# Pairwise bilinear products: a loop over four tiles, and the loads of x moved into the stores' queue

## The chip, the cores and the metric

The kernel runs on one core of a Trainium2 chip. The time is that of the device for one launch, in microseconds (us), from the median of several launches. Five engines work side by side, each on its own list of instructions: PE (matrix products), DVE, ACT and POOL (elementwise), and SP, which here only issues transfers. Transfers are carried by 16 DMA engines. A transfer issued by SP or ACT is cut into 16 parts, one for each DMA engine, and its semaphore is complete when the last of the 16 parts has landed.

## The reference

x has the shape (4096, 24, 64): 4096 rows of 24 fields with 64 numbers each. For each of the 276 pairs of fields i < j there is a 64x64 matrix W, and the output has the shape (4096, 276, 64).

```python
i_idx, j_idx = pairs of itertools.combinations(range(24), 2)
y = jnp.einsum('bpe,pef->bpf', x[:, i_idx, :], W) * x[:, j_idx, :]
```

All is float32. The output has 289 MB, x 25 MB and W 4.5 MB.

## The kernel before, in words

The rows are cut into 32 tiles of 128. W lies in SBUF throughout, two fields (a couple, m) on the two halves of the partitions. For a tile, PE transposes the 12 couples of x in four groups of three into PSUM (`transposes`, L251), and ACT copies them to `xt_sb` (`evacuate`, L194). PE then multiplies the transposed couple by the columns of W of its pairs (`multiply`, L262), into one of four PSUM buffers `unit`. For the pairs whose first field is 0 to 13, DVE multiplies the result in PSUM by x_j into a staging buffer `out_sb` (L337). For fields 14 to 22, ACT copies the result into `pool_sb` (L218) and POOL multiplies it there by x_j (L242). The order of these units in a tile is the list `UNITS`; transposes of the next tile stand between the units of this one.

SP stores a tile in four transfers: three chunks of `out_sb` (2752, 2240 and 2400 KB) and one of `pool_sb` (1440 KB). `out_sb` has five buffers (`OUT_SLOTS = 5`), taken in turn by the three chunks of each tile, and `pool_sb` has two (`POOL_SLOTS = 2`), taken in turn by the tiles. Before DVE writes into an `out_sb` it waits for the store that last read it, and before ACT writes the first part of a `pool_sb` it waits for the store two tiles back:

```python
act.wait_ge(pool_stored[tile % POOL_SLOTS], 16 * (tile // POOL_SLOTS))
...
dve.wait_ge(stored[g % OUT_SLOTS], stored_before(g))
```

x has four buffers. SP loads tiles 0 (in two parts, one by ACT) to 3 among the loads of W at the start. From then on ACT loads x: ahead of tile t it waits until DVE and POOL have finished tile t - 1 (`scaled`, `pooled`), and issues the load of tile t + 3 (768 KB, L189) in its own queue. The profile calls SP's queue q1 and ACT's q10. Instructions are themselves fetched by DMA, in queues q8 and q14.

Each engine's program is written out for all 32 tiles by Python's `for` in `all_tiles`, and every wait is on a constant.

Of the kernel before, what the change touches and what calls it, by code (L numbers as in the profile page):

```python
# [8 lines left out]
X_BUFFERS = 4  # L9
UNIT_BUFFERS = 4  # L10
# [14 lines left out]
def pairwise_bilinear(nc, x, w, out):  # L25
# [77 lines left out]
    with ExitStack() as ctx:  # L103
# [44 lines left out]
        def stores_of(g):  # L148

            return 2 if g < len(CHUNKS) else 1  # L150

        def stored_before(g):

            return 16 * sum(stores_of(k) for k in range(g % OUT_SLOTS, g, OUT_SLOTS))

        @block.sync
        def _(sp):
            cut = X0_FIELDS * E
            sp.dma_start(x_sb[0][:, cut:], x_tiles[0, :, cut:]).then_inc(x_loaded[0], 16)  # L159
            for n, (a, b) in enumerate(zip(W_CUTS, W_CUTS[1:])):  # L160
                sp.dma_start(w_sb[:, a:b], w[:, a:b]).then_inc(w_loaded[n], 16)  # L161
                if W_CUTS[n + 1] == W_FIRST[2]:
                    sp.dma_start(x_sb[1][:], x_tiles[1]).then_inc(x_loaded[1], 16)
            for t in range(2, X_BUFFERS):
                sp.dma_start(x_sb[t][:], x_tiles[t]).then_inc(x_loaded[t], 16)

            def store(tile, buf, loads, first, left):
                for n, fields in enumerate(CHUNKS):
                    slot = (tile * len(CHUNKS) + n) % OUT_SLOTS
                    for i0, i1 in FIRST_CHUNKS[n] if first else [fields]:  # L170
# [9 lines left out]
            all_tiles(store)  # L180
            for n in range(OUT_SLOTS):
                sp.wait_ge(stored[n], stored_before((TILES * len(CHUNKS) - 1 - n) // OUT_SLOTS * OUT_SLOTS + OUT_SLOTS + n))
            for n in range(POOL_SLOTS):
                sp.wait_ge(pool_stored[n], 16 * ((TILES - 1 - n) // POOL_SLOTS + 1))

        @block.scalar
        def _(act):
            def load_x(tile, buf):
                act.dma_start(x_sb[buf][:], x_tiles[tile]).then_inc(x_loaded[buf], 16)  # L189
# [7 lines left out]
            def tile_program(tile, buf, loads, first, left):  # L197
                if first:
                    cut = X0_FIELDS * E
                    act.dma_start(x_sb[0][:, 0:cut], x_tiles[0, :, 0:cut]).then_inc(x_first, 16)  # L200
                    for k in range(TRANSPOSES):
                        evacuate(0, k, 0, k)
                elif left >= AHEAD_LOADS:

                    act.wait_ge(scaled, tile * SCALED)
                    act.wait_ge(pooled, tile * POOLED)
                    load_x(tile + AHEAD_LOADS, (buf + AHEAD_LOADS) % X_BUFFERS)
                for at, (kind, k) in enumerate(UNITS):
                    s = at % UNIT_BUFFERS
                    if kind == "pool":  # L210
                        act.wait_ge(pool_ready, tile * POOLS + k + 1)
                        if k == 0 and tile >= POOL_SLOTS:

                            act.wait_ge(pool_stored[tile % POOL_SLOTS], 16 * (tile // POOL_SLOTS))  # L214
                        for u, h, i, j0, jn in pool_pieces:
                            if u == k:
                                o = (pairs(POOL_CHUNK[0], i) + j0) * E
                                nc.scalar.copy(pool_sb[tile % POOL_SLOTS][:, o:o + jn * E],  # L218
                                               unit_ps[s][:, h, 0:jn * E]).then_inc(staged, 1)
                    elif kind == "transpose" and left:  # L220
                        evacuate(tile + 1, k, (buf + 1) % 2, s)

            all_tiles(tile_program)

        @block.gpsimd
        def _(pool):
# [4 lines left out]

            def tile_program(tile, buf, loads, first, left):
                if first:
                    pool.wait_ge(x_first, 16)
                pool.wait_ge(x_loaded[buf], 16 * loads)
                for n, (u, h, i, j0, jn) in enumerate(pool_pieces):
                    pool.wait_ge(staged, tile * POOLED + n + 1)
                    o = (pairs(POOL_CHUNK[0], i) + j0) * E
                    xj = (i + 1 + j0) * E

                    here = pool_sb[tile % POOL_SLOTS][:, o:o + jn * E]
                    nc.gpsimd.tensor_tensor(here, here, x_sb[buf][:, xj:xj + jn * E], ALU.mult).then_inc(pooled, 1)  # L242

            all_tiles(tile_program)

        @block.tensor
        def _(pe):
# [26 lines left out]

            def tile_program(tile, buf, loads, first, left):
                if first:
                    pe.wait_ge(identity_ready, 1)
                    pe.wait_ge(x_first, 16)
                    transposes(0, 0, 0)
                    transposes(1, 0, 1)  # L280
                weights = 0
                for at, (kind, k) in enumerate(UNITS):
                    s = at % UNIT_BUFFERS
                    if first and at == 1:
# [5 lines left out]
                    if first and at < UNIT_BUFFERS:  # L290

# [10 lines left out]
                    if kind == "transpose":  # L302
                        if k == 0:
                            pe.wait_ge(x_loaded[(buf + 1) % X_BUFFERS],
                                       16 * (loads + (1 if buf == X_BUFFERS - 1 else 0)))
                        transposes(k, (buf + 1) % X_BUFFERS, s)
                        continue
                    unit = (vector_units if kind == "vector" else pool_units)[k]
                    if first:
# [5 lines left out]
                    multiply(unit, s, buf % 2, vector_ready if kind == "vector" else pool_ready)  # L315

            all_tiles(tile_program)

        @block.vector
        def _(dve):  # L320
            def tile_program(tile, buf, loads, first, left):
                if first:
                    dve.wait_ge(x_first, 16)
                dve.wait_ge(x_loaded[buf], 16 * loads)
                g = tile * len(CHUNKS) - 1
                for n, (u, h, i, j0, jn) in enumerate(vector_pieces):
                    if j0 == 0 and i in [c[0] for c in CHUNKS]:
                        g += 1
                        if g >= OUT_SLOTS:

                            dve.wait_ge(stored[g % OUT_SLOTS], stored_before(g))
# [3 lines left out]
                    o = (pairs(CHUNKS[g % len(CHUNKS)][0], i) + j0) * E  # L335
                    xj = (i + 1 + j0) * E
                    nc.vector.tensor_tensor(out_sb[g % OUT_SLOTS][:, o:o + jn * E], unit_ps[s][:, h, 0:jn * E],  # L337
                                            x_sb[buf][:, xj:xj + jn * E], ALU.mult).then_inc(scaled, 1)

            all_tiles(tile_program)  # L340

# [23 lines left out]
```

## Time and profile before

| what | value |
|---|---|
| median of 3 runs | 770.41 us (770.36 to 770.68) |
| the profiled execution | 770.59 us, of which the span from the first to the last instruction is 768.5 us |
| busy: PE, DVE, POOL, ACT | 82%, 76%, 33%, 23% of the span |
| DMA | 319.89 MB, mean 416 GB/s; each of 39 slices of 40 is at 90% busy or more |
| read from and written to HBM | 29.88 MB, 289.41 MB |
| granted clock of PE, mean | 0.923 of full speed |

The table is of one execution. "Busy" of DMA is the mean over the 16 DMA engines.

### The profile page before, as it was taken

Reading aid. Unit: us, or ns where it says so; the run is one execution under the profiler, and the core shown is the slowest. Engines: PE = TensorE matmul, PEld = TensorE weight load, DVE = VectorE, ACT = ScalarE, POOL = GpSimd, SP = SyncE. Lnnn points to the kernel's source line nnn. Section 1 sums busy time; section 2 is a strip of 40 time slices with the busy share of each in tenths; the row PEclk is TensorE's granted clock in tenths of the full one; section 3 lists DMA queues with packets and bytes.
Section 4 is the critical chain, followed back from the end, with each engine's and each line's share of the span. In section 5 each row is a group of like instructions: output and inputs, shape, how many; then the busy total and the mean of one; then the engine's idle time right before and its main releaser. Section 6 shows DMA issues by size and latency. Waiting matters only on the chain.

```text
span 768.5 us, 9248 instructions
## 1 busy us (share of the span) xinstructions
PE 630.3 (82%) x3392; PEld 398.1 (52%) x3392; DVE 581.0 (76%) x1152; ACT 174.3 (23%) x481; POOL 253.4 (33%) x358
## 2 busy tenths in 40 slices
PE   6999799888799696988788968699796889879750
PEld 3666466555465454665455545455554556546430
DVE  4999697768779586877778868689596887869760
ACT  2222222112222122221122212122121222212210
POOL 1444333224333233322333414243232333324330
PEclk9999999989989898999999989899898999989995
DMA  9999999999999999999999999999999999999992
GB/s 357 418 432 426 430 431 424 429 431 425 430 426 427 426 426 427 433 425 422 429 426 428 428 424 426 428 432 422 427 422 424 427 428 426 427 419 408 429 424 100
DMA packets 24957, 319.89 MB, mean 416 GB/s; under 512 B 2768, under 2 KB 2768, under 8 KB 8272
## 3 DMA queue, kind: packets, MB, share of 16 engines
q1 hardware_dynamic: 20736, 296.89, 91.1%
q10 hardware_dynamic: 4176, 22.42, 7.0%
q8 instruction: 27, 0.44, 0.2%
q14 instruction: 18, 0.15, 0.0%
HBM read 29.88 MB, written 289.41 MB: 415 GB/s over the span
## 4 chain that ended last, share of the span: by engine, by line
DMA 53%; PE 33%; POOL 6%; DVE 2%; ACT 1%; issue 1%; SPq 0%; POOLq 0%; ACTq 0%; DVEq 0%
DMA out_dram<-pool_sb 52%; PE unit L262 30%; POOL pool_sb L242 6%; PE unit L251 3%; DVE out_sb L337 2%; ACT pool_sb L218 1%; DMA x_sb<-x_dram 1%; SPq L161 0%; POOLq L103 0%; SPq L159 0%; ACTq L214 0%; DVEq L333 0%
## 5 line engine op out<-in xcount | busy, mean ns | idle before, releaser
L337 DVE TENSOR_TENSOR out_sb<-unit,x_sb 128x448 f32<-128x448 f32 (+3 forms) x1152 | 581.0, 579 | 160.8 <-PE unit L262 160.0
L262 PE MATMUL unit<-w_sb,xt_sb 64*128 64x448 f32 (+7 forms) x3008 | 573.3, 518 | 103.2 <-ACT pool_sb L218 102.9
L262 PEld LDWEIGHTS unit<-w_sb,xt_sb 64*128 64x128 f32 x3008 | 357.9, 199 | 262.8 <-ACT pool_sb L218 118.4
L242 POOL TENSOR_TENSOR pool_sb<-pool_sb,x_sb 128x256 f32<-128x256 f32 (+6 forms) x352 | 252.7, 741 | 490.2 <-ACT pool_sb L218 490.2
L218 ACT COPY pool_sb<-unit 128x256 f32<-128x256 f32 (+6 forms) x352 | 114.4, 385 | 444.4 <-PE unit L262 253.0
L194 ACT COPY xt_sb<-unit 128x384 f32<-128x384 f32 x128 | 61.5, 481 | 122.4 <-PE unit L251 122.4
L251 PEld LDWEIGHTS unit<-identity,x_sb 128*128 128x128 f32 x384 | 40.2, 142 | 80.0 <-DVE out_sb L337 67.0
L251 PE MATMUL unit<-identity,x_sb 128*128 128x128 f32 x384 | 70.2, 293 | 7.9 <-DMA x_sb<-x_dram 6.6
L194 ACT ACT_TABLE_LOAD x1 | 1.3, 1283 | 1.2 <-PEq L358 1.2
L229 POOL TENSOR_SCALAR_AFFINE_SELECT identity<-identity 128x128 f32<-128x128 f32 x1 | 0.3, 295 | 0.2 <-POOL identity L227 0.2
L227 POOL MEMSET identity<- 128x128 f32 x1 | 0.2, 205 | 0.3 <-POOLq L358 0.3
L358 POOL MEMSET const-float32-0.0<- 128x1 f32 x1 | 0.1, 99 | 0.2 <-issue 0.2
L358 POOL MEMSET const-bfloat16-1.0<- 128x1 bf16 x1 | 0.1, 102 | 0.0
L358 POOL MEMSET const-uint8-127<- 128x1 uint8 x1 | 0.1, 102 | 0.0
L358 POOL MEMSET const-float32-1.0<- 128x1 f32 x1 | 0.1, 99 | 0.0
## 6 DMA issues: line engine op xcount, KB each, us to landing
out_dram<-out_sb SPq DMA_DIRECT2D x31, 2752.0 KB, 27.7
out_dram<-out_sb SPq DMA_DIRECT2D x31, 2400.0 KB, 26.6
out_dram<-out_sb SPq DMA_DIRECT2D x31, 2240.0 KB, 26.9
out_dram<-pool_sb SPq DMA_DIRECT2D x32, 1440.0 KB, 27.4
x_sb<-x_dram ACTq DMA_DIRECT2D x28, 768.0 KB, 12.4
x_sb<-x_dram SPq DMA_DIRECT2D x3, 768.0 KB, 14.1
out_dram<-out_sb SPq DMA_DIRECT2D x1, 1472.0 KB, 15.4
out_dram<-out_sb SPq DMA_DIRECT2D x1, 1440.0 KB, 13.6
```

The costliest lines, as they stand in the source:

```text
L194: nc.scalar.copy(xt_sb[buf][:, m0:m1].rearrange("p m b -> p (m b)"), unit_ps[s][:, 0, 0:(m1 - m0) * P]).then_inc(xt_ready, 1)
L218: nc.scalar.copy(pool_sb[tile % POOL_SLOTS][:, o:o + jn * E], unit_ps[s][:, h, 0:jn * E]).then_inc(staged, 1)
L227: nc.gpsimd.memset(identity[:], 0.0).then_inc(zeroed, 1)
L229: nc.gpsimd.affine_select(out=identity[:], in_=identity[:], compare_op=ALU.not_equal, fill=1.0, base=0, pattern=[[-1, P]], channel_multipl ...
L242: nc.gpsimd.tensor_tensor(here, here, x_sb[buf][:, xj:xj + jn * E], ALU.mult).then_inc(pooled, 1)
L251: done = nc.tensor.transpose(unit_ps[s][:, 0, (m - m0) * P:(m - m0 + 1) * P], x_sb[buf][:, 2 * m * E:2 * (m + 1) * E], identity[:])
L262: done = nc.tensor.matmul(unit_ps[s][:, h, 0:jn * E], xt_sb[buf][rows, m, :], w_sb[rows, col:col + jn * E], start=True, stop=True)
L337: nc.vector.tensor_tensor(out_sb[g % OUT_SLOTS][:, o:o + jn * E], unit_ps[s][:, h, 0:jn * E], x_sb[buf][:, xj:xj + jn * E], ALU.mult).then ...
L358: nc = bacc.Bacc("TRN2", target_bir_lowering=False, num_devices=1)
```

## The change

`all_tiles` now runs tiles 0 and 1 written out, tiles 2 to 25 as six rounds of a loop whose body is four tiles, and tiles 26 to 31 written out. In the loop the counts that waits are made against are worked out in registers. The body has four tiles because buffers are picked by tile number, so that four tiles must bring every ring back to its start; for that `OUT_SLOTS` goes from 5 to 4 (12 chunks in four tiles). ACT issues no load of x after the first. SP issues the load of tile t + 4 right behind the `pool_sb` store of tile t, in its own queue, with no wait of its own beyond the ones it has already passed.

```diff
-    OUT_SLOTS = 5
+    OUT_SLOTS = 4
...
-        AHEAD_LOADS = X_BUFFERS - 1
-
-        def all_tiles(program):
-
-            for t in range(TILES):
-                program(t, t % X_BUFFERS, t // X_BUFFERS + 1, t == 0, TILES - 1 - t)
...
+        LOOP_TILES = 4
+        LOOP_FIRST = 2
+        ROUNDS = (TILES - X_BUFFERS - LOOP_FIRST) // LOOP_TILES
...
+        def all_tiles(eng, program):
+
+            for t in range(LOOP_FIRST):
+                program(t, t, 0, TILES - 1 - t)
+            with eng.Fori(0, ROUNDS) as c:
+                for t in range(LOOP_FIRST, LOOP_FIRST + LOOP_TILES):
+                    program(c * LOOP_TILES + t, t, c, X_BUFFERS)
+            for t in range(LOOP_FIRST + ROUNDS * LOOP_TILES, TILES):
+                program(t, t, 0, TILES - 1 - t)
+
+        def x_loads(t, rounds):
+
+            return (rounds * (LOOP_TILES // X_BUFFERS) + t // X_BUFFERS + 1) * 16
+
+        def stored_before(t, rounds, n):
+
+
+            g = t * len(CHUNKS) + n
+            doubles = 1 if g % OUT_SLOTS < len(CHUNKS) else 0
+            return (rounds * (LOOP_TILES * len(CHUNKS) // OUT_SLOTS) + g // OUT_SLOTS + doubles) * 16
...
                 sp.wait_ge(pooled, (tile + 1) * POOLED)
                 sp.dma_start(out_tiles[tile, :, pair_cols(*POOL_CHUNK)],
-                             pool_sb[tile % POOL_SLOTS][:]).then_inc(pool_stored[tile % POOL_SLOTS], 16)
...
+                             pool_sb[t % POOL_SLOTS][:]).then_inc(pool_stored[t % POOL_SLOTS], 16)
+                if left >= X_BUFFERS:
+
+                    load_x(tile + X_BUFFERS, t + X_BUFFERS)
...
-                elif left >= AHEAD_LOADS:
-
-                    act.wait_ge(scaled, tile * SCALED)
-                    act.wait_ge(pooled, tile * POOLED)
-                    load_x(tile + AHEAD_LOADS, (buf + AHEAD_LOADS) % X_BUFFERS)
```

On SP, around the end of tile 0 and in tile 1, before (five numbered `out_sb`, no load of x among the stores):

```order
L174 DMA out_dram<-out_sb2 128x2944 [waits scaled]
L177 DMA out_dram<-pool_sb0 128x2880 [waits pooled]
L174 DMA out_dram<-out_sb3 128x5504 [waits scaled]
L174 DMA out_dram<-out_sb4 128x4480 [waits scaled]
L174 DMA out_dram<-out_sb0 128x4800 [waits scaled]
L177 DMA out_dram<-pool_sb1 128x2880 [waits pooled]
```

On SP from the same place, now, up to the first store in the loop:

```order
L194 DMA out_dram<-out_sb2 128x2944 [waits scaled]
L197 DMA out_dram<-pool_sb0 128x2880 [waits pooled]
L185 DMA x_sb0<-x_dram 128x1536
L194 DMA out_dram<-out_sb3 128x5504 [waits scaled]
L194 DMA out_dram<-out_sb0 128x4480 [waits scaled]
L194 DMA out_dram<-out_sb1 128x4800 [waits scaled]
L197 DMA out_dram<-pool_sb1 128x2880 [waits pooled]
L185 DMA x_sb1<-x_dram 128x1536
L152 UNCONDITIONAL_BRANCH
L152 ISA
L194 ISA [waits scaled]
L194 DMA out_dram<-out_sb2 128x5504
```

Each `pool_sb` store is followed by a load of x, the ring of `out_sb` turns after number 3, and the loop begins behind tile 1, with register work (ISA, REGISTER_ALU) ahead of its stores.

On PE, the start of a tile before (tile 2):

```order
L262 MATMUL unit0<-w_sb,xt_sb0 128x512 [waits xt_ready,scaled]
L262 MATMUL unit0<-w_sb,xt_sb0 128x512
L262 MATMUL unit1<-w_sb,xt_sb0 128x512 [waits scaled]
L262 MATMUL unit1<-w_sb,xt_sb0 128x448
L262 MATMUL unit2<-w_sb,xt_sb0 128x64 [waits staged]
```

On PE, the same tile now, which is the first of the loop's body:

```order
L152 ISA
L314 ISA [waits scaled]
L280 MATMUL unit0<-w_sb,xt_sb0 128x512 [waits xt_ready]
L280 MATMUL unit0<-w_sb,xt_sb0 128x512
L287 REGISTER_ALU
L280 MATMUL unit1<-w_sb,xt_sb0 128x512 [waits scaled]
L280 MATMUL unit1<-w_sb,xt_sb0 128x448
L289 ISA
L280 MATMUL unit2<-w_sb,xt_sb0 128x64 [waits staged]
```

The matmuls and their waits are the same; one register instruction stands ahead of nearly every waiting pair. PE's body of four tiles holds 119 of them (103 REGISTER_ALU and 16 ISA), some 30 for a tile.

## Rows read from the trace of the kernel before

**Rows 1.** The page: transfers by queue, and bytes in the span.
```profile
q1 hardware_dynamic: 20736, 296.89, 91.1%
q10 hardware_dynamic: 4176, 22.42, 7.0%
q8 instruction: 27, 0.44, 0.2%
q14 instruction: 18, 0.15, 0.0%
```

**Rows 2.** The page: busy time and instruction counts by engine.
```profile
PE 630.3 (82%) x3392; PEld 398.1 (52%) x3392; DVE 581.0 (76%) x1152; ACT 174.3 (23%) x481; POOL 253.4 (33%) x358
```

**Rows 3.** Chain that ended last, in order of time: start us, us, what.
```profile
50.30 20.01 DMA out_dram<-pool_sb
...
88.18 28.48 DMA out_dram<-pool_sb
...
654.83 27.34 DMA out_dram<-pool_sb
...
702.76 22.89 DMA out_dram<-pool_sb
```

**Rows 4.** Stretches: busy us by engine, PE's granted clock, DMA share, GB/s.
```profile
16.00:20.00 4.00, 4.00 (x27) 2.38 (x24) 4.00 (x10) 0.97 (x3) 1.01 (x2) 1.00 1.02 411
20.00:24.00 4.00, 4.00 (x24) 2.73 (x23) 3.89 (x10) 1.18 (x3) 1.55 (x2) 1.00 1.03 411
...
100.00:200.00 100.00, 87.64 (x472) 56.32 (x470) 80.51 (x161) 24.16 (x67) 34.58 (x48) 0.93 1.01 429
...
300.00:400.00 100.00, 80.35 (x426) 51.58 (x424) 74.62 (x148) 21.81 (x62) 31.59 (x44) 0.91 1.01 426
```

**Rows 5.** The same view, where the last x load has been issued.
```profile
680.00:690.00 10.00, 7.49 (x29) 4.69 (x31) 4.12 (x8) 1.56 (x5) 1.32 (x3) 0.66 0.97 411
690.00:700.00 10.00, 10.00 (x64) 7.05 (x60) 9.62 (x21) 3.27 (x9) 3.84 (x5) 1.00 0.97 414
700.00:710.00 10.00, 9.47 (x56) 5.39 (x55) 9.27 (x18) 2.13 (x8) 4.06 (x7) 1.00 0.95 403
```

**Rows 6.** The same view, the end of the span, and two short stretches of it.
```profile
750.00:755.00 5.00, 0.00 (x0) 0.00 (x0) 0.00 (x0) 0.00 (x0) 0.00 (x0) 0.50 0.59 248
755.00:760.00 5.00, 0.00 (x0) 0.00 (x0) 0.00 (x0) 0.00 (x0) 0.00 (x0) 0.50 0.08 34
760.00:768.50 8.50, 0.00 (x0) 0.00 (x0) 0.00 (x0) 0.00 (x0) 0.00 (x0) 0.50 0.05 22
...
754.00:756.00 2.00, 0.00 (x0) 0.00 (x0) 0.00 (x0) 0.00 (x0) 0.00 (x0) 0.50 0.14 61
756.00:758.00 2.00, 0.00 (x0) 0.00 (x0) 0.00 (x0) 0.00 (x0) 0.00 (x0) 0.50 0.06 27
```

**Rows 7.** Transfers in 755 to 768.5 us by queue: packets, MB, share.
```profile
q1 hardware_dynamic: 27, 0.36, 6.2%
```

**Rows 8.** Transfers in 8 to 12 us, then in 4 to 20 us.
```profile
q1 hardware_dynamic: 365, 1.63, 100.6%
q1 hardware_dynamic: 1607, 6.40, 100.2%
```

**Rows 9.** SP's queue around 310 us: start, us, what.
```profile
310.69 12.15 SPq L174 DMA_DIRECT2D out_dram<-out_sb  x3
325.26 0.33 SPq L177 DMA_DIRECT2D out_dram<-pool_sb  x1
```

**Rows 10.** Transfers by issue: KB each, median us to landing.
```profile
out_dram<-out_sb SPq DMA_DIRECT2D x31, 2752.0 KB, 27.7
x_sb<-x_dram ACTq DMA_DIRECT2D x28, 768.0 KB, 12.4
```

More of the change, by code:

```diff
@@ L3 @@
 from contextlib import ExitStack
+import itertools
 import numpy as np
@@ L165, in _, with load_x, store @@
                 sp.dma_start(x_sb[t][:], x_tiles[t]).then_inc(x_loaded[t], 16)
-            def store(tile, buf, loads, first, left):
+            def load_x(tile, t):
+                buf = t % X_BUFFERS
+                sp.dma_start(x_sb[buf][:], x_tiles[tile]).then_inc(x_loaded[buf], 16)
+            def store(tile, t, rounds, left):
                 for n, fields in enumerate(CHUNKS):
-                    slot = (tile * len(CHUNKS) + n) % OUT_SLOTS
-                    for i0, i1 in FIRST_CHUNKS[n] if first else [fields]:
+                    slot = (t * len(CHUNKS) + n) % OUT_SLOTS
+                    for i0, i1 in FIRST_CHUNKS[n] if t == 0 else [fields]:
                         last = max(u for u, (m, _) in enumerate(vector_units) if i0 <= 2 * m < i1)
@@ L195, in evacuate, with tile_program @@
                                unit_ps[s][:, 0, 0:(m1 - m0) * P]).then_inc(xt_ready, 1)
-            def tile_program(tile, buf, loads, first, left):
-                if first:
+            def tile_program(tile, t, rounds, left):
+                if t == 0:
                     cut = X0_FIELDS * E
@@ L211, in tile_program @@
                         act.wait_ge(pool_ready, tile * POOLS + k + 1)
-                        if k == 0 and tile >= POOL_SLOTS:
-                            act.wait_ge(pool_stored[tile % POOL_SLOTS], 16 * (tile // POOL_SLOTS))
+                        if k == 0 and t >= POOL_SLOTS:
+                            act.wait_ge(pool_stored[t % POOL_SLOTS], pool_stored_before(t, rounds))
                         for u, h, i, j0, jn in pool_pieces:
@@ L230, in _, with tile_program @@
                                     pattern=[[-1, P]], channel_multiplier=1).then_inc(identity_ready, 1)
-            def tile_program(tile, buf, loads, first, left):
-                if first:
+            def tile_program(tile, t, rounds, left):
+                if t == 0:
                     pool.wait_ge(x_first, 16)
-                pool.wait_ge(x_loaded[buf], 16 * loads)
+                pool.wait_ge(x_loaded[t % X_BUFFERS], x_loads(t, rounds))
                 for n, (u, h, i, j0, jn) in enumerate(pool_pieces):
@@ L239, in tile_program @@
                     xj = (i + 1 + j0) * E
-                    here = pool_sb[tile % POOL_SLOTS][:, o:o + jn * E]
-                    nc.gpsimd.tensor_tensor(here, here, x_sb[buf][:, xj:xj + jn * E], ALU.mult).then_inc(pooled, 1)
-            all_tiles(tile_program)
+                    here = pool_sb[t % POOL_SLOTS][:, o:o + jn * E]
+                    nc.gpsimd.tensor_tensor(here, here, x_sb[t % X_BUFFERS][:, xj:xj + jn * E], ALU.mult).then_inc(pooled, 1)
+            all_tiles(pool, tile_program)
         @block.tensor
@@ L273, in free, with tile_program @@
                     pe.wait_ge(xt_ready, (tile + 1) * TRANSPOSES + k + 1)
-            def tile_program(tile, buf, loads, first, left):
-                if first:
+            def tile_program(tile, t, rounds, left):
+                if t == 0:
                     pe.wait_ge(identity_ready, 1)
@@ L283, in tile_program @@
                     s = at % UNIT_BUFFERS
-                    if first and at == 1:
+                    if t == 0 and at == 1:
                         pe.wait_ge(x_loaded[0], 16)
@@ L289, in tile_program @@
                         continue
-                    if first and at < UNIT_BUFFERS:
+                    if t == 0 and at < UNIT_BUFFERS:
                         pe.wait_ge(xt_ready, at + 1 if at < 2 else TRANSPOSES)
@@ L303, in tile_program @@
                         if k == 0:
-                            pe.wait_ge(x_loaded[(buf + 1) % X_BUFFERS],
-                                       16 * (loads + (1 if buf == X_BUFFERS - 1 else 0)))
-                        transposes(k, (buf + 1) % X_BUFFERS, s)
+                            pe.wait_ge(x_loaded[(t + 1) % X_BUFFERS], x_loads(t + 1, rounds))
+                        transposes(k, (t + 1) % X_BUFFERS, s)
                         continue
                     unit = (vector_units if kind == "vector" else pool_units)[k]
-                    if first:
+                    if t == 0:
                         m, pieces = unit
```

55 lines of the change are left out of this document (28 added, 27 removed).

## The prediction

> **What bounds the kernel now.** Start with the transfers by queue and the stretches. In the stretches between 16 and 400 us the 16 DMA engines are all busy, share 1.01 to 1.03, from 100 us on at 426 to 429 GB/s [rows 4]. PE, the busiest engine, has 82% [rows 2]. So transfers bound the kernel. The chain of waits says the same in another way: it goes from a `pool_sb` store over its landing to ACT's first copy two tiles on, and through that tile's work to the next such store [rows 3]. The landing takes 27 to 28 us of it, because a store queues behind those before it.
>
> Then look at the end, which tells more. Between 754 and 756 us the share is 0.14, two DMA engines of 16, and from 756 us on 0.06, which is one, at 27 GB/s, a sixteenth of the full rate [rows 6]. All that moves from 755 us on is 27 packets of the stores' queue, 6.2% of 16 engines [rows 7]. One DMA engine is thus 12 us behind the second slowest. For the mean of the other 15: the shares after 750 us times the lengths, 0.59 x 5 + 0.08 x 5 + 0.05 x 8.5, are 3.78 us, so 60 engine-us; 18 are the slow one's, the other 42 over 15 engines are 2.8 us each. They end at 752.8 us on the mean and the slow one at 768.0, 15.2 us later. They also stood idle for (0.03 + 0.03 + 0.05) x 10 = 1.1 us between 680 and 710 us [rows 5]. The slow one had 16.3 us more to do.
>
> What more? Every store and load is cut evenly, so the extra is none of theirs. PE's instructions arrive in 27 fetches (q8, 0.44 MB, 16 KB each) and those of the other engines in 18 smaller ones (q14) [rows 1]. If one DMA engine carries all of q8, its surplus is 0.44 MB at 26.7 GB/s (427 / 16), or 16.5 us. That fits the 16.3. I can't see from these views which engine carries q8; this is an inference from two sizes that agree.
>
> A third reading agrees. A buffer is free only when the slowest of the 16 parts has landed, so the compute engines march to the slow one. From 88.18 to 702.76 us the chain takes 13 steps of two tiles, 23.64 us a tile [rows 3]. A tile moves 9.83 MB (stores of 8832 KB and 768 KB of x), which at 427 GB/s are 23.0 us. The fast engines eat their backlog by 0.6 us a tile, and this is why they first run dry at 680 us, with the last stores landing faster (22.9 us).
>
> **The change part by part.**
>
> *Fewer instruction fetches.* PE has 6784 records, products and weight loads [rows 2], in 27 fetches, so 251 for a fetch and 212 for a tile. Now two tiles stand written out (424, 1.7 fetches), a body of four (848 and 119 register instructions, 3.9 fetches) and six more (1272, 5.1). If the body is fetched once and the rounds after it find it there, that is 11 fetches in place of 27. Price of one: 16.3 us / 27 = 0.60. From below, the lead of the second slowest alone, 12 / 27 = 0.44; from above, q8's own share, 0.2% of 768.5 us on 16 engines, 0.91. The tile paces give (23.64 - 23.0) x 26 tiles / some 23 fetches in that stretch = 0.7. I take 0.60, as it uses all that the idle end shows: 16 x 0.60 = **9.6 us less** on the slow engine. It then ends at 758.4, still behind the second slowest at about 756, so the whole of it counts; more than 12 would not.
>
> *Loads of x in the stores' queue.* 28 loads move from q10 to q1, the same bytes. In q10 a DMA engine moved 22.42 MB in 7.0% of the span, 26.05 GB/s for each engine; loads alone in q1, in 8 to 12 us, ran at 1.63 MB in 100.6% of 4 us on 16, 25.3 [rows 1, 8]. The 28 loads are 22.0 MB, 1.376 MB an engine: 52.8 us against 54.4, **1.6 us more**. From below, the stores' own 26.5 GB/s (q1, rows 1): 51.9, 0.9 less. From above, the mean of 4 to 20 us, 24.95: 2.4 more [rows 8]. I take 1.6, the only stretch of loads alone. The load's landing goes from 12.4 us [rows 10] to about that of a store, 24 us, but it is issued at the end of tile t and first needed in tile t + 3, some two tiles or 46 us on: hidden. If that cover were gone, PE's transposes would wait.
>
> The page "Perfetto Trace Analysis" of the Trainium skill (section "DMA Optimizations") advises the opposite of this step, one issuing engine for inputs and another for outputs, above all with loops. [...]
>
> *Four `out_sb` for five.* DVE may write a chunk when the store four chunks back has landed: 4/3 of a tile, 31 us, less the writing of one chunk, about 6 us (two gaps in the 12.15 us of three stores [rows 9]), so a landing must be within 25 us, where it now takes 27.7 [rows 10]. DVE's first write waits and the stores are issued some 3 us later. That only shortens the backlog: the fast engines would keep 25 - 12 = 13 us of it at the worst, and a chunk comes every 6 us. **Nothing.** If the backlog did run out, each missing microsecond in a tile would cost one.
>
> *Register work and branches.* PE's tile needs 18.9 us when nothing holds it (88.18 - 50.30 = 37.9 for two tiles [rows 3]), and the pace is 23.6, so 4.7 us a tile are free: 30 register instructions may take 0.16 us each. The trace shows none; the nearest row above is the issue of a transfer, 0.33 us [rows 9], the bound below is nothing. I take it as hidden, with the four-tile jump inside the same slack. ACT loses its wait ahead of each load; it then waits for the `pool_sb` store anyway: nothing.
>
> The sum: the profiled 770.59 (span 768.5 and 2.1 around it) - 9.6 + 1.6 = 762.6; the median of the runs lies 0.2 lower: **762.4 us**.
>
> **The rivals.**
>
> *The loop is fetched again each round (slower, or no gain).* If a jump back finds its code gone, each round fetches its 3.9 and one more for the place it jumps to: 4.9 x 6 + 6.8 = 36 fetches, 9 more than now: + 5.4 + 1.6, **777 us**; without the extra one 30 fetches, 774. The point at which it decides is 24 fetches: below, the 0.60 each that are saved pay for the loads. For it: the q8 fetches come at an even pace, one for each 251 instructions, which is how a stream that keeps nothing looks. Against it: such a stream looks the same whether old code is kept or not, as nothing jumps back. Chance 0.30, and 0.05 more for worse than that, where each jump also throws away what had been fetched ahead.
>
> The page "Runtime: NRT & Kernel Launch" of the Trainium skill (section "Instruction fetch mechanics") states this rule: fetching is sequential, and a taken branch to a place outside the present window of two pages has to fetch it, with a stall. By it the loop would end where this rival does. It also gives PE four times the instruction memory of the others, 2048 instructions, into which a body of some 970 would go. No run here shows either yet.
>
> *Turning costs in one queue (same).* In 16 to 24 us loads and stores follow each other in q1, and the rate is 411 where it is 429 later [rows 4]: 8 x 18 / 429 = 0.34 us lost. If that was one turn from loads to stores, 28 cost 9.4 us, and eat the gain: 770.4 - 9.6 + 9.4 = **770 us**. Against it: tile 0's stores are in small pieces. Chance 0.07.
>
> *PE becomes the bound (slower).* At 0.33 us, 30 register instructions are 9.9 us a tile, 28.8 in all, for 24 tiles: 5 x 24 = 120 us more. It needs over 0.16 each. Chance 0.03.
>
> **How the numbers follow.** The forecast has 0.55: 757 (all 12 us, loads free) to 766 (16 x 0.44, loads + 2.4). The second fetch has 0.30, 773 to 778; turns 0.07; worse cases 0.08. The range 757 to 778 leaves out the worse cases and a little at each end. 0.2% is 1.5 us, about what a measurement can tell. Faster: 0.55 and part of the turns, 0.59; same 0.06; slower 0.35.
>
> **What would show it.** Right: q8 at about 11 packets and 0.18 MB; the slow engine's lone stretch at the end 2 to 4 us long where it was 12; the pace of a tile near 23.1 us; no q10 but for one load. Wrong: q8 at 27 or more, with a longer lone end; if q8 falls and the lone end stays, q8 wasn't the surplus; if DMA share falls under 1 in mid-span, four buffers or the registers starve it.

## The result, and the profile after

| launches on one chip | median of all, us | lowest to highest | launches | ratio to the kernel before, 95% interval |
|---|---|---|---|---|
| before | 770.38 | 770.14 to 770.68 | 4 | 1 |
| changed | 785.83 | 778.4 to 792.67 | 4 | 1.0123 [1.009, 1.0157] |
| changed, second set (after_again) | 789.66 | 785.17 to 793.23 | 6 | 1.0245 [1.022, 1.0271] |

The change makes the kernel slower, by 15 to 19 us of median where 8 less were forecast. The changed kernel's times scatter over 14 us, those of before over half a microsecond. A ratio leaves out launches over 1.5% above the kernel's fastest, so the first set's 1.0123 is that of its two shortest launches, and the second set had none to leave out.

The page of the changed kernel: span, busy time of the engines, GB/s in 40 slices, and transfers by queue (packets, MB, share of 16 DMA engines).

```profile
span 788.4 us, 11204 instructions
...
PE 650.6 (83%) x3392; PEld 390.6 (50%) x3392; DVE 582.1 (74%) x1152; ACT 176.3 (22%) x481; POOL 252.0 (32%) x358
...
GB/s 352 427 429 425 414 428 427 422 418 421 416 420 422 402 415 409 402 400 413 387 400 410 402 420 393 412 403 409 382 417 405 396 426 394 414 421 400 430 428 201
...
q1 hardware_dynamic: 24768, 318.91, 97.9%
q10 hardware_dynamic: 144, 0.39, 0.1%
q8 instruction: 10, 0.16, 0.1%
q14 instruction: 10, 0.07, 0.0%
```

Against [rows 1] the fetches of PE's instructions fell from 27 to 10, and the loads of x are all but gone from q10: the change did what it says. No compute engine is busier by more than 3% of the span [rows 2], and DVE's share of the span fell. What fell is the rate, from the fourteenth slice on, 256 us into the span.

The changed kernel's stretches (length, busy us of PE, PEld, DVE, ACT and POOL, then granted clock, DMA share, GB/s), first a long one, then two short ones in it, then the end.

```profile
300.00:400.00 100.00, 85.55 (x447) 52.13 (x445) 75.97 (x152) 23.10 (x63) 32.98 (x46) 0.92 0.99 402
...
442.00:444.00 2.00, 0.00 (x0) 0.00 (x0) 1.13 (x3) 0.00 (x0) 0.00 (x0) 1.00 1.05 326
490.00:492.00 2.00, 0.00 (x0) 0.00 (x0) 0.00 (x0) 0.00 (x0) 0.00 (x0) 1.00 0.95 294
...
775.00:780.00 5.00, 0.00 (x0) 0.00 (x0) 0.00 (x0) 0.00 (x0) 0.00 (x0) 0.50 0.34 145
780.00:785.00 5.00, 0.00 (x0) 0.00 (x0) 0.00 (x0) 0.00 (x0) 0.00 (x0) 0.50 0.23 100
785.00:788.40 3.40, 0.00 (x0) 0.00 (x0) 0.00 (x0) 0.00 (x0) 0.00 (x0) 0.50 0.11 47
```

Read share and GB/s together. Between 300 and 400 us the same 16 engines were 1.01 busy and moved 426 GB/s before [rows 4]; now they are 0.99 busy and move 402. Per busy engine that is 406 where it was 422. So most of the loss is in packets that take longer (a packet here is one of the 128 rows of a transfer), and only a part in idle engines. From 442 to 444 us the share is 1.05 and the rate 326: all are busy, and a quarter less is moved. At the end there is no longer one late engine but several: 0.34, then 0.23, then 0.11, where before it was 0.06 for 12 us [rows 6].

The packet records say which ones. A packet of a `pool_sb` store has 11520 bytes and usually takes 432 ns; one of a whole load of x has 6144 bytes and takes 234 ns. In the stretches of low rate the last one or two packets of a `pool_sb` store take about 850 ns on each engine concerned, and the first ones of the load behind it mostly 350 to 1050 ns, up to 26 slow packets within 2 us. The records don't name the DMA engine of a packet; up to ten slow ones are open at the same time, so about ten engines are concerned. For each kernel I added up what packets took beyond the usual time of their size, from 25 us on, in engine-us, with the excesses over 80 ns apart from the smaller ones (4 to 80 ns):

| kernel | span, us | small | large |
|---|---|---|---|
| before | 768.5 | 35 | 67 |
| changed | 788.4 | 52 | 349 |
| changed, second set | 790.1 | 54 | 373 |

The changed kernel's excess is (52 + 349) - (35 + 67) = 299 engine-us more. Over 16 engines this is 18.7 us; the span is 19.9 longer. That is the loss of the mean engine. It is nearly all in the column of large excesses, and in every kernel these all but stop when the last load of x is over (1 to 4 engine-us behind it).

One thing DVE's waits tell: they are now for the stores.

```profile
DVE out_sb L355 <- DMA out_dram<-out_sb: 109.8, 29, 6.3
```

That is 109.8 us in 29 waits, where before none was listed. They are no cause by themselves: the kernel before with four `out_sb`, measured below at the same time as with five, has 94.6 us of them in 35 waits.

### The profile page after: what moved, and what is told of

Read it like the earlier page. It is cut to its first block, busy times and chain, and to the rows that moved or that the text cites. A ratio compares the mean times of both kernels' runs of the same rounds, so it can differ in the third digit from the quotient of the medians.

```text
span 788.4 us, 11204 instructions
## 1 busy us (share of the span) xinstructions
PE 650.6 (83%) x3392; PEld 390.6 (50%) x3392; DVE 582.1 (74%) x1152; ACT 176.3 (22%) x481; POOL 252.0 (32%) x358
## 4 chain that ended last, share of the span: by engine, by line
issue 55%; POOL 16%; DMA 13%; PE 7%; DVE 5%; POOLq 1%; ACT 0%; DVEq 0%; SPq 0%; ACTq 0%
POOL pool_sb L260 16%; DMA out_dram<-out_sb 10%; PE unit L280 6%; DVE out_sb L355 5%; DMA out_dram<-pool_sb 3%; PE unit L269 1%; DMA x_sb<-x_dram 1%; POOLq L255 1%; ACT pool_sb L236 0%; POOLq L104 0%; POOLq L152 0%; POOLq L253 0%; DVEq L351 0%; SPq L197 0%; ACTq L232 0%
## 5 line engine op out<-in xcount | busy, mean ns | idle before, releaser
L355 DVE TENSOR_TENSOR out_sb<-unit,x_sb 128x448 f32<-128x448 f32 (+3 forms) x1152 | 582.1, 577 | 181.9 <-DMA out_dram<-out_sb 109.8
L280 PE MATMUL unit<-w_sb,xt_sb 64*128 64x448 f32 (+7 forms) x3008 | 592.1, 526 | 103.6 <-DVE out_sb L355 101.7
L280 PEld LDWEIGHTS unit<-w_sb,xt_sb 64*128 64x128 f32 x3008 | 349.0, 199 | 285.4 <-DVE out_sb L355 196.2
L269 PE MATMUL unit<-identity,x_sb 128*128 128x128 f32 x384 | 72.5, 300 | 9.4 <-DMA x_sb<-x_dram 5.7
## 6 DMA issues: line engine op xcount, KB each, us to landing
out_dram<-out_sb SPq DMA_DIRECT2D x31, 2240.0 KB, 22.6
out_dram<-pool_sb SPq DMA_DIRECT2D x32, 1440.0 KB, 23.2
```

Of the source, the lines that this page charges most:

```text
L269: done = nc.tensor.transpose(unit_ps[s][:, 0, (m - m0) * P:(m - m0 + 1) * P], x_sb[buf][:, 2 * m * E:2 * (m + 1) * E], identity[:])
L280: done = nc.tensor.matmul(unit_ps[s][:, h, 0:jn * E], xt_sb[buf][rows, m, :], w_sb[rows, col:col + jn * E], start=True, stop=True)
L355: nc.vector.tensor_tensor(out_sb[slot][:, o:o + jn * E], unit_ps[s][:, h, 0:jn * E], x_sb[t % X_BUFFERS][:, xj:xj + jn * E], ALU.mult).the ...
```

## The experiments

Times are medians with lowest, highest and number of launches; each ratio is to the kernel before on the same chip (770.34 to 770.59 us). The expectations call the experiments by short names, e1 to e15, which stand here in brackets. The theory under test is at first that of the prediction, that fetches make the late engine; the rivals are the loads in the stores' queue, four buffers, and the loop's register work. Theory A of the first expectations takes the saving on fetches as real and puts the loss on the loads.

**Two separable parts: the loop, and the loads.** The first kernel (e1) is the changed one with the loads given back to ACT. The second (e2) is the kernel before, unrolled and with five `out_sb`, with the loads behind the `pool_sb` stores. The third (e3) is the kernel before with four `out_sb`.

```diff
# loop, four out_sb, loads by ACT (against the changed kernel)
-                if left >= X_BUFFERS:
-                    load_x(tile + X_BUFFERS, t + X_BUFFERS)
+                elif left >= X_BUFFERS - 1:
+                    act.wait_ge(scaled, tile * SCALED)
+                    act.wait_ge(pooled, tile * POOLED)
+                    ... act.dma_start(x_sb[buf][:], x_tiles[tile + X_BUFFERS - 1])
# loads by SP alone (against before)
+                if left >= X_BUFFERS:
+                    sp.dma_start(x_sb[buf][:], x_tiles[tile + X_BUFFERS]).then_inc(x_loaded[buf], 16)
# four out_sb alone (against before)
-    OUT_SLOTS = 5
+    OUT_SLOTS = 4
```

> The changed kernel with its loop and four out_sb, but the loads of x issued by ACT in its own queue, as before the change. Theory A (a load that follows the pool_sb store in one queue stretches the packets around it, and this ate the gain): 761 us, 759 to 764, and no 11520-byte packet group at more than 433 ns on the mean; q8 at 10 packets, as now. Rival B (four out_sb starve the transfers): 775 us or more, and DVE waits on out_sb stores as in the changed kernel. Rival C (the loop itself, by its registers or jumps): 775 us or more too, while the kernel before with four out_sb stays at 770.

> The kernel before, written out and with five out_sb, and only the loads of x moved behind the pool_sb stores in SP's queue. Theory A: slower by as much as the changed kernel or more, 778 to 800 us, since nothing is saved on fetches, and scattered from run to run. Rivals B and C: 770 to 772 us.

> The kernel before with four out_sb and nothing else changed. Theory A: 770.4 us, within 1 us. Rival B: 778 us or more. Rival C: 770.4 us.

Measured: the loop with loads by ACT 775.11 us (775.06 to 775.73, 5), 1.0061 [1.0048, 1.0074]. Loads by SP 775.23 (771.82 to 777.73, 6), 1.0061 [1.0038, 1.0084]. Four buffers 770.43 (770.09 to 771.87, 12), 1.0001 [0.9993, 1.001].

None of the three theories fits alone. The loop costs 4.8 us by itself, as rival C had it, and four buffers cost nothing, against rival B. The loads cost 4.9 us, which no theory had: theory A wanted 778 us or more, the rivals at most 772.

The first kernel contradicts the prediction's main step. It has the few fetches, and is slower. Lines of its page, and its end:

```profile
span 773.3 us, 11256 instructions
...
q8 instruction: 10, 0.16, 0.1%
q14 instruction: 9, 0.07, 0.0%
...
760.00:765.00 5.00, 0.00 (x0) 0.00 (x0) 0.00 (x0) 0.00 (x0) 0.00 (x0) 0.50 0.15 63
765.00:773.30 8.30, 0.00 (x0) 0.00 (x0) 0.00 (x0) 0.00 (x0) 0.00 (x0) 0.50 0.05 23
```

One DMA engine alone at the end, share 0.05 at 23 GB/s, with 10 fetches as with 27. How far the last of a store's 16 parts lands behind the 15th is its lag (median over the stores of 50 us of the span). In this kernel no q8 packet at all moves between 123 and 615 us, and in that time the lag grows from under 2 us (at 100 to 150) to 14.9 (500 to 550). Before, with 17 fetches of PE between 130 and 610 us, it grew from 0.9 to between 8 and 9. Fetches of PE don't make it. Parts that each cost 0, 4.8 and 4.9 us are also far from the 15 to 19 of the whole: they don't add.

**PE alone written out again (e4).** This tells fetches from register work: PE has its 27 fetches back, and 685 fewer instructions are executed.

```diff
+            if eng is nc.tensor:
+                for t in range(TILES):
+                    program(t, t, 0, TILES - 1 - t)
+                return
```

> As e1_loop_act_loads, but PE's program written out for all 32 tiles and only the other four engines in the loop. Theory A with the one DMA engine that carries PE's 27 fetches as the late one: 770 us, some 9.6 us more than e1, and the lone stretch at the end 11 to 12 us long. If the late engine has another cause: the time of e1 within 2 us. q8 at 27 packets in both.

Measured (loads by ACT): 773.57 us (773.42 to 774.94, 5), 1.0042 [1.0029, 1.0055]. Span and q8:

```profile
span 773.1 us, 10571 instructions
...
q8 instruction: 27, 0.44, 0.2%
```

17 more fetches and 685 fewer instructions give 1.5 us less. At 0.60 us each the fetches would have added 10. The executed instructions are the next suspect; at 2.4 ns each, the rate found below, 685 are worth 1.6 us and the 17 fetches next to nothing.

**Instructions that do nothing.** A wait that is already fulfilled, many times over, on an engine with time to spare: first on SP behind each `out_sb` store (e5), then on POOL behind each product (e9). The reverse (e8) is a kernel that executes less: DVE's two products of a unit, where both halves have the same width, become one instruction over both (1152 down to 800), the same elements.

```diff
# SP: 1860 more in the profile
+                        for _ in range(0 if first else 40):
+                            sp.wait_ge(x_loaded[1], 16)
# POOL: some 2015 more
+                    for _ in range(0 if first else 11):
+                        pool.wait_ge(x_loaded[1], 16)
# DVE: 352 fewer (against before)
+                    if both and h:
+                        continue
...
+                        out_ap = two(out_ap, (F - 1 - i + step) * E)
+                        x_ap = two(x_ap, (1 + step) * E)
+                        ps_ap = unit_ps[s][:, 0:2, 0:jn * E]
+                    nc.vector.tensor_tensor(out_ap, ps_ap, x_ap, ALU.mult).then_inc(scaled, 1)
```

> The kernel before, and on SP, which is idle most of the time, some 1860 more instructions that do nothing: waits on a load of x that has long landed, 20 instructions behind each out_sb store from tile 1 on. They run within 1 to 2 us of a 6 us gap. Theory D (each executed instruction of any engine slows one DMA engine a little, and the 2000 register instructions of the loop are what e1 and e4 pay): 774 to 776 us, the lone late DMA engine some 4 us later. If the loop's cost has another cause: 770.4 us within 1.

> The kernel before, with some 2015 more waits that are already met on POOL, six instructions behind each of its products from tile 1 on. As e5, on another engine. Theory D (any engine's): 780 to 786 us. If it is SP's own queue that suffers from more instructions on SP (its issue of transfers): 770 to 772 us.

> The kernel before, with DVE multiplying both halves of a unit in one instruction where they have the same width: 352 instructions fewer (1152 to 800), the same sums and the same transfers. Theory D (an executed instruction of any engine costs the late DMA engine 2.4 ns, as in e1, to 7 ns, as in e5): 0.8 to 2.5 us less, 768 to 769.7 us. If the number of instructions is nothing to the DMA engines: 770.4 us, since DVE is not the bound.

| kernel | instructions | median us (lowest to highest, launches) | ratio | lag at 400 to 450 us |
|---|---|---|---|---|
| before | 9248 | 770.34 (769.86 to 771.19, 17) | 1 | 7.3 us |
| DVE merged | 8896 | 769.01 (768.54 to 769.28, 11) | 0.9982 [0.9974, 0.9991] | 6.6 |
| POOL waits | 11264 | 774.97 (774.74 to 775.42, 5) | 1.0062 [1.0049, 1.0075] | 10.1 |
| loop, PE unrolled | 10571 | 773.57 | 1.0042 | 10.0 |
| loop, loads by ACT | 11256 | 775.11 | 1.0061 | 12.1 |
| SP waits | 11108 | 783.59 (783.38 to 784.63, 4) | 1.0171 [1.0158, 1.0184] | 15.1 |

The SP waits cost 8 us more than the 774 to 776 expected, the POOL waits 5 us less than the lower end of 780 to 786; the merged kernel came out as expected. More instructions go with a later late engine. Per instruction over that of before: POOL 4.6 us / 2016 = 2.3 ns, the loop 4.8 / 2008 = 2.4, the loop without PE's 3.2 / 1323 = 2.4, DVE's 1.3 / 352 = 3.7, SP's 13.0 / 1860 = 7.0. The merged kernel's lines, to hold against [rows 2]:

```profile
span 767.1 us, 8896 instructions
...
PE 629.6 (82%) x3392; PEld 405.2 (53%) x3392; DVE 563.9 (74%) x800; ACT 174.2 (23%) x481; POOL 253.5 (33%) x358
```

PE's work and the transfers are those of before. DVE is also 17 us less busy, but it isn't the bound, and the lag is shorter, so I put the 1.3 us down to the instructions. It is the fastest kernel of the study, by 0.2% only. The SP waits differ in kind too: they stand in the engine that issues the stores, and why each costs three times POOL's isn't settled.

These three kernels alone don't tell executing from fetching, as their instructions are written out and have to be fetched as well. The lines of q14, for the POOL waits, the SP waits and the merged kernel, where before had 18 packets [rows 1]:

```profile
q14 instruction: 35, 0.28, 0.1%
```

```profile
q14 instruction: 33, 0.27, 0.1%
```

```profile
q14 instruction: 15, 0.12, 0.0%
```

POOL's 17 more packets, of 8 KB each, would take one DMA engine 5.2 us at 26.7 GB/s (an estimate), about what was measured. The loop speaks against them: between 126 and 615 us it has no packet in q8 or q14, and its lag grows faster than with the POOL waits (12.1 us against 10.1 at 400 to 450 us).

The packets of the late engine show the cost itself. Those of a store that move between the landing of its 15th part and of its 16th are the late engine's. From 100 to 700 us in the kernel before, 86% of the 440 packets found in this way take longer than is usual for their size, by 23 ns on the mean; of all other packets of stores 7% do, and the mean is 6 ns. In the loop with loads by ACT the late engine's are 26 ns over, with the POOL waits 30, and in the merged kernel 24, so the measure is too coarse for its 1.3 us. A small delay on nearly every packet is not what a few dozen fetches would leave.

At the end of a kernel, with no engine computing, the delay is gone: the 17 last packets of the late engine take their usual time in each of these kernels. With the SP waits one engine is alone again, for the whole of the last 11.7 us:

```profile
765.00:770.00 5.00, 0.00 (x0) 0.00 (x0) 0.00 (x0) 0.00 (x0) 0.00 (x0) 0.50 0.08 33
770.00:781.70 11.70, 0.00 (x0) 0.00 (x0) 0.00 (x0) 0.00 (x0) 0.00 (x0) 0.50 0.06 24
```

**Relieving the late engine (e6).** Four `pool_sb` stores (tiles 8, 14, 20 and 26) are cut into rows 0 to 119 and rows 120 to 127, to see whether it is the last of the 16 that is late, and what an uneven cut costs.

```diff
+                for rows in [slice(0, 120), slice(120, P)] if tile in SPLIT else [slice(0, P)]:
+                    sp.dma_start(out_tiles[tile, rows, pair_cols(*POOL_CHUNK)],
+                                 pool_sb[tile % POOL_SLOTS][rows]).then_inc(pool_stored[tile % POOL_SLOTS], 16)
```

> The kernel before, with the pool_sb stores of tiles 8, 14, 20 and 26 cut into rows 0 to 119 and rows 120 to 127. 120 rows make 15 parts, so the last of the 16 DMA engines gets nothing of them but what 8 rows in 8 parts give to the first eight. If the late DMA engine of the kernel before is that last one: it has 4 x 3.5 us less to do, 757 to 762 us. If it is another: 770 to 773 us.

Measured: 791.32 us (788.74 to 791.85, 5), 1.026 [1.0246, 1.0273]. Neither forecast holds. Of the 32 counts of the first cut store two arrive within 2 us of its issue and 23 with the data, so it went out in 15 and 8 parts, as meant. The lag is 7.1 us at 400 to 450 us, behind two of the cuts, where it was 7.3 before, so this cut doesn't reach the late engine. Most of the 21 us come in bursts of slow packets after each of the four cuts, some 50 to 60 engine-us each. In the stretches behind the first cut:

```profile
220.00:230.00 10.00, 9.70 (x56) 6.12 (x53) 9.18 (x18) 2.65 (x7) 5.02 (x6) 1.00 1.02 366
230.00:240.00 10.00, 0.00 (x0) 0.00 (x0) 1.26 (x3) 0.00 (x0) 0.00 (x0) 0.59 0.98 363
240.00:250.00 10.00, 8.87 (x43) 5.93 (x43) 6.06 (x13) 2.26 (x7) 1.56 (x4) 0.73 1.02 434
```

Fully busy, and 60 GB/s lower for 20 us: it is the picture of the changed kernel, from another edit. How transfers are cut and follow each other in one queue can thus cost far more than their bytes.

**Where the load stands.** The loads by SP, five buffers, unrolled, in two other places: whole, behind the first `out_sb` store of the next tile (e7), or in three parts of eight fields, one behind each `out_sb` store (e10).

```diff
+                    if n == 0 and tile and left >= X_BUFFERS - 1:
+                        sp.dma_start(x_sb[prev][:], x_tiles[tile + X_BUFFERS - 1]).then_inc(x_loaded[prev], 16)
# or
+                    if tile and left >= X_BUFFERS - 1:
+                        part = slice(n * 8 * E, (n + 1) * 8 * E)
+                        sp.dma_start(x_sb[prev][:, part],
+                                     x_tiles[tile + X_BUFFERS - 1, :, part]).then_inc(x_loaded[prev], 16)
```

> The kernel before, written out and with five out_sb, with SP issuing each load of x, but behind the first out_sb store of the next tile (2752 KB) and not behind the pool_sb store. If the cost of e2 lies in a load's standing next to the small pool_sb store: 770 to 771 us. If it lies in loads standing in the stores' queue at all: 773 us or more, as e2, and now the 22016-byte packets are stretched.

> The kernel before, with SP issuing the loads of x in its own queue in three parts of 8 fields, one behind each out_sb store of the next tile. If the cost of e2 and e7 comes from a long burst of loads (all DMA engines reading HBM at once for 1.8 us): at most 772 us, and little scatter. If any load in the stores' queue costs, turn by turn: as e7 or more, 776 us and up, as there are three turns for one.

Measured: whole behind the first chunk 778.91 us (772.03 to 788.84, 7), ratio 1.006 [1.0036, 1.0085] of its shorter launches; in thirds 773.39 (772.82 to 775.42, 5), 1.0044 [1.0031, 1.0057]. A whole load costs wherever it stands, and makes the times scatter. What is stretched is the store just ahead of it: behind the first chunk 211 of the chunk's packets (22016 bytes) are over 80 ns late and 11 of `pool_sb`'s, where behind `pool_sb` it was 12 and 327. Thirds cost 3.0 us, between the two forecasts (at most 772 us, and 776 and up), and scatter less. Their large excess is about 65 engine-us, as before (67), where the whole load behind the `pool_sb` store has 170.

**All parts together, one left out at a time.** Four kernels: loads by SP with four `out_sb`, unrolled (e11, all of the change but the loop); loads by SP, five `out_sb`, with POOL's idle waits (e12: do extra instructions make the loads dearer?); the changed kernel with PE unrolled (e13); and the changed kernel once more.

> The kernel before, written out, with SP issuing the loads of x behind the pool_sb stores and with four out_sb: all of the change but the loop. The parts measured one by one sum to 775 (loads + 4.9, four out_sb + 0). If four out_sb make the loads' cost worse (the DMA engines that are ahead run dry, meet again at the next store and then turn to the load together): 783 us or more. If it is the loop's extra instructions that make it worse: 774 to 777 us.

> The kernel before, written out, five out_sb, SP issuing the loads of x behind the pool_sb stores, and the 2015 waits that are already met on POOL of e9. The parts sum to 770.4 + 4.9 + 4.6 = 780. If extra instructions make the loads' cost worse: 785 us or more.

> The changed kernel with PE's program written out, the other engines in the loop: 27 fetches for PE in place of 10, and 714 register instructions fewer. With the loads in ACT's queue the same step gave 1.5 us less. 784 to 788 us if that holds; 795 us or more if PE's fetches fall on a DMA engine that is late here.

> The changed kernel once more, beside the others. What e1, e2 and e3 give if they simply add: 770.4 + 4.8 + 4.9 + 0 = 780 us, scattered as e2 and e7 are, where the first runs had 778 to 793.

Measured: all but the loop 793.76 us (793.28 to 794.68, 4), 1.0303 [1.0289, 1.0317]. Loads and POOL's waits 781.35 (779.48 to 783.68, 4), 1.0142 [1.0123, 1.0161]. Changed with PE unrolled 792.32 (788.49 to 795.04, 5), 1.0278 [1.0251, 1.0306]. The changed kernel again, 789.66, is in the first table.

So four buffers make the loads' cost worse, as the 783 us or more of that forecast had it. The second is close to the 780 of a plain sum, the third lies between its two forecasts, and the last is 10 us above a plain sum.

The first settles most of it: four buffers 0.1 us, the loads 4.9, the two together 23.2. Its row of GB/s falls in the same way as that of the changed kernel; the row of the loads with five buffers, below it, does not:

```profile
GB/s 360 423 431 423 426 422 424 425 423 417 421 420 420 380 421 413 402 407 410 399 411 385 398 429 396 416 407 399 424 389 416 408 397 388 421 405 346 422 428 215
```

```profile
GB/s 361 413 431 424 421 426 425 425 423 419 420 424 420 419 419 417 421 422 421 423 431 423 428 411 420 416 405 424 428 416 419 429 415 427 431 425 396 411 433 187
```

The large excess is 342 engine-us with both, 170 with the loads and 89 with the four buffers. Extra instructions simply add: 4.9 and 4.6 were measured apart, 10.8 together, 1.3 more than their sum and within the scatter of 4 us. So the loop isn't what makes the loads dear; there it even seems to help (789.66 and 792.32 us with it against 793.76 without), by less than the changed kernel's launches scatter, and partly on other chips.

**The same with the loads in thirds.** If it is the long load behind the `pool_sb` store that meets the four buffers badly, cutting it in three must bring back most of the 23 us with four buffers too, without the loop (e14) and with it (e15).

```diff
# against the loads in thirds
-    OUT_SLOTS = 5
+    OUT_SLOTS = 4
# the changed kernel with the same thirds
+                    if t and left >= X_BUFFERS - 1:
+                        prev = (t - 1) % X_BUFFERS
+                        part = slice(n * 8 * E, (n + 1) * 8 * E)
+                        sp.dma_start(x_sb[prev][:, part],
+                                     x_tiles[tile + X_BUFFERS - 1, :, part]).then_inc(x_loaded[prev], 16)
```

> e10 (written out, SP issues the loads of x in three parts, one behind each out_sb store) with four out_sb, so e11 with the load cut in three. If what e11 adds comes from DMA engines that turn together from a store to a long load: 772 to 778 us. If four out_sb with any loads in the stores' queue are enough, by starving the transfers: 790 us or more.

> The changed kernel with its loop, four out_sb and SP's loads, but each load in three parts of 8 fields, one behind each out_sb store of the next tile. Parts: 3.1 (e10) + 4.8 (e1, the loop) - 2.6 (PE's fetches, e13 against the changed kernel) give 775 to 778 us; 788 us or more if cutting the load does nothing.

Measured: thirds with four buffers 773.45 us (773.12 to 774.48, 5), 1.004 [1.0027, 1.0053]. The changed kernel with thirds 778.24 (776.88 to 781.58, 6), 1.0104 [1.0087, 1.012]. With thirds, four buffers cost nothing (773.45 and 773.39), where with whole loads they cost 18.3 (23.2 - 4.9). The first is within its 772 to 778 us, the second at the upper end of its 775 to 778. The loop on top costs 4.8 us, the same as with loads by ACT. Between 300 and 400 us, first thirds with four buffers, then whole loads with four:

```profile
300.00:400.00 100.00, 86.30 (x461) 50.59 (x461) 78.74 (x157) 23.35 (x65) 35.32 (x49) 0.97 1.01 426
```

```profile
300.00:400.00 100.00, 85.90 (x434) 51.87 (x436) 75.36 (x150) 21.94 (x60) 31.37 (x44) 0.91 1.00 406
```

The same bytes in the same queue with the same buffers: 426 and 406 GB/s at all but the same share. Cutting the load also moved it, from behind the `pool_sb` store to behind the `out_sb` stores, and with four buffers no run has a whole load there; so which of the two brings back the 20 us isn't told apart.

## Why the prediction was wrong

**Transfers bound the kernel: right.** They still do, at a share of 0.99 in the changed kernel between 300 and 400 us.

**The count of fetches: right.** 11 were forecast for PE, 10 are there. The body of some 970 instructions was fetched once and kept over six rounds: nothing in q8 between 123.6 and 628.8 us. The rival of a loop that is fetched again each round is thus refuted for PE; q14 is empty in that time too. Its rule, from "Runtime: NRT & Kernel Launch" of the Trainium skill (section "Instruction fetch mechanics"), did not hold for this body, which is longer than two such pages; the figure of 2048 instructions of the same section agrees with what was kept.

**The late engine's surplus is the fetches, at 0.60 us each, so 9.6 us less: wrong, and the step that failed first.** The surplus was real, and its size agreed with q8's bytes on one engine by chance. The premise that failed is "every store and load is cut evenly, so the extra is none of theirs": the bytes are even, but the late engine's own packets of the stores take longer, 23 ns each before where the others' excess is 6. For the some 1000 packets of stores that an engine carries this gives 17 us, an estimate to hold against the 16.3. With 10 fetches the same lone engine ended as late, and its lag grew through 490 us without a fetch. The prediction had named this test ("if q8 falls and the lone end stays, q8 wasn't the surplus"). At most 1.5 us of the sum belong to PE's loop, on the losing side, where the loads are ACT's.

**Register work is hidden: wrong, by 4.8 us.** The argument was about PE's time, and there it held: in the loop with loads by ACT the transfers go at 426 GB/s and a share of 1.01 between 300 and 400 us, as before, so PE didn't become the bound. What the instructions cost shows on the DMA side, where the late engine has nothing to spare. The loop has some 2000 more of them, and 2000 idle waits on POOL cost the same, 4.6 us.

**Loads in the stores' queue, 1.6 us more, at most 2.4: mis-sized.** Alone they measured 4.9, with a scatter of 6 us. I had priced the bytes at the rate of loads alone; the cost is where a store ends and a load begins, with packets that take two to four times their usual time. The rival of turning costs had named the place (411 GB/s where loads and stores follow each other in [rows 4]), at 9.4 us twice too dear for this part alone, and got a chance of 0.07 since tile 0's small pieces seemed to explain the 411. The page "Perfetto Trace Analysis" of the Trainium skill (section "DMA Optimizations"), which speaks for one engine for inputs and another for outputs, is borne out by the kernels here: none with the loads in the stores' queue was as fast as before.

**Four `out_sb`, nothing: right alone, wrong in this kernel.** Alone 0.1 us. With whole loads behind the `pool_sb` store they cost 18.3 us, the largest term of all, and no rival had it. Each edit had been costed against the kernel before; no step asked what two of them do together. Its reading of the landing was near: DVE does wait now, and the landing of the 2240 KB store went from 26.9 to 22.6 us.

The terms as measured: loads 4.9, four buffers with them 18.3 more, in all 23.2 above before; the loop in that company about 4 less or nothing, which gives the 789.66 of the second set. The forecast of 762.4 and the range to 778 missed both.

**What stays open.** Why whole loads meet four buffers so badly is argued, not shown: four buffers cap how far the early DMA engines can run ahead. In the changed kernel, from 250 us on, ten parts of an `out_sb` store land within 1 us and the other six 4 to 15 us after them, and the slow packets show that many engines come to the change from store to load together: 22 bursts of 12 or more slow packets within 2 us, of up to 26, and 26 bursts without the loop. With five buffers there are 3 such bursts, of up to 19. But there nine parts land level too, within 0.5 us at 500 to 550 us, and the loop with loads by ACT has 14 bursts, of up to 33 packets, and loses 4.8 us only. So engines that turn together are a mark of the loss, and no run here takes apart whether they are its cause.

Open too is by what path an executed instruction slows one DMA engine, and why one of SP costs more. Every launch here has a recorded span and granted clock, so none ran without the profiler, and the runs don't tell whether it is an instruction that costs or the record of it.

## What to carry to other kernels

When transfers bound a kernel, an engine's free time didn't make its instructions free here: watch how late the slowest of the 16 parts lands, and the bytes moved per busy DMA engine, not the share alone. Here long loads were best kept out of the stores' queue, or else cut in small parts. Before adding up the costs of several edits, ask whether two of them meet in one queue. Two sizes that agree are a reason for an experiment, not an attribution: a kernel with few fetches and all else alike would have told.

## What the runs showed of the hardware

- With more executed instructions one DMA engine is later: 2.3 and 2.4 ns for each on POOL and in the loop, some 3.7 on DVE and 7.0 on SP, even where they are fulfilled waits. In the kernel before its packets take 23 ns more than usual on the mean (432 to 818 ns by size), those of the others 6. At the end, with no engine computing, it moves them in the usual time.
- PE's loop body of some 970 instructions was fetched once for six rounds: no packet in q8 between 123.6 and 628.8 us.
- Where a whole load stands behind a store in one queue, the last packets of the store (usually 432 ns) took about 850 ns and the first of the load (usually 234) 350 to 1050, on about ten DMA engines at a time, at a busy share of 1.05 and 326 GB/s.
- Cutting four stores unevenly, 120 rows and 8, cost 21 us.
- Kernels with whole loads in the stores' queue scatter by 4 to 17 us from launch to launch, except that with four buffers and no loop (1.4); all others scatter by 0.5 to 5 us.
